# The gather indices of the node passes are copied by ScalarE instead of GpSimd in a graph network kernel

### Which function is being tuned?

```python
x = _layernorm(x + _L0_gnn_ref(x, ...))   # mean over edges, @ W_l.T, + x @ W_r.T, relu, + x
x = _layernorm(x + _L1_gnn_ref(x, ...))   # two relational layers: segment sums + x @ root + bias
x = _layernorm(x + _L2_gnn_ref(x, ...))   # x @ W + b, then mean over edges
x = _layernorm(x + _L3_gnn_ref(x, ...))   # a GCN layer, then a GAT layer with softmax over edges
```

### What does the change do?

The copy of a batch's six indices leaves GpSimd's queue. ScalarE does it as a new first stage, `stage_index`, four batches ahead (BSLOTS = 4), once the slot is free; GpSimd waits for the slot and for the index. All loops stay.

```diff
@@ GpSimd @@
                     def gather(i, s, n, pp, r):
                         pool.wait_ge(batch_done[s].sem, batch_done[s].at(i))
-                        pool.nop(nofuse=True)
-                        pool.tensor_copy(ends[0:pp, s, 0:r], o.ends[0:pp, bass.ds(n * R, r)]).then_inc(idx_ready[s].sem, 1)
                         pool.wait_ge(idx_ready[s].sem, idx_ready[s].at(i + 1))
                         pool.nop(nofuse=True)
                         for q in range(r):
@@ ScalarE @@
+                    def stage_index(i, s, n, pp, r):
+                        act.wait_ge(batch_done[s].sem, batch_done[s].at(i))
+                        act.copy(ends[0:pp, s, 0:r], o.ends[0:pp, bass.ds(n * R, r)]).then_inc(idx_ready[s].sem, 1)
+
                     if not norm:
-                        batches(act, (2, copy_out), (0, relu), (0, store))
+                        batches(act, (BSLOTS, stage_index), (2, copy_out), (0, relu), (0, store))
                     elif matrix is None:
-                        batches(act, (1, deviate), (0, normalise), (0, store))
+                        batches(act, (BSLOTS, stage_index), (1, deviate), (0, normalise), (0, store))
                     else:
-                        batches(act, (3, copy_out), (1, deviate), (0, normalise), (0, store))
+                        batches(act, (BSLOTS, stage_index), (3, copy_out), (1, deviate), (0, normalise), (0, store))
```

### What did one profiled run look like?

One profiled execution on the slowest core, in us unless ns is written; L12 is line 12 of the kernel. 1 busy time (PEld: TensorE's weight loads), 2 busy tenths in 40 slices (PEclk: granted clock), 3 DMA queues, 4 the chain that ended last, 5 costly groups with the idle time before them and its releaser, 6 DMA issues. The chain is left out here.

```text
span 7762.3 us, 118126 instructions
## 1 busy us (share of the span) xinstructions
PE 4682.2 (60%) x20832; PEld 3211.5 (41%) x20832; DVE 4674.4 (60%) x14919; ACT 2802.3 (36%) x7598; POOL 5215.6 (67%) x5383
## 2 busy tenths in 40 slices
PE   5654453597888978889899890000287700006888
PEld 1211111376765667766566670000166600004555
DVE  7655554776777844478677664553355444545766
ACT  0233121474554323333355672335333300153444
POOL 0477676276777867778677676776666577676654
PEclk9655555698998999999999995555589955557998
DMA  1000000266884468754699766776677633367887
GB/s 17 6 2 2 6 2 8 69 195 227 274 269 143 140 208 270 267 169 140 230 354 351 249 194 232 271 267 192 186 251 249 229 100 100 106 203 255 296 294 255
DMA packets 568698, 1411.74 MB, mean 182 GB/s; under 512 B 166037, under 2 KB 324434, under 8 KB 568642
## 3 DMA queue, kind: packets, MB, share of 16 engines
q0 software_dynamic: 215840, 524.84, 23.8%
q1 hardware_dynamic: 296066, 578.31, 22.2%
q10 hardware_dynamic: 56736, 308.03, 10.1%
HBM read 940.06 MB, written 470.69 MB: 182 GB/s over the span
## 5 line engine op out<-in xcount | busy, mean ns | idle before, releaser
L1093 POOL DMA_INDIRECT in_n<-seg_d,ends_n x1955 | 2030.4, 1039 | 777.2 <-issue 495.1
L1137 ACT COPY xT_n<-ps_n 128x512 f32<-128x512 f32 x975 | 509.0, 594 | 1908.4 <-PE ps_n L1112 1904.7
L1124 PE MATMUL ps_n<-w_g,xT_n 128*128 128x256 f32 x3128 | 891.7, 430 | 134.5 <-DVE u_n L1217 134.0
L1124 PE MATMUL ps_n<-w_root,xT_n 128*128 128x256 f32 x3128 | 839.6, 410 | 95.1 <-DVE u_n L1214 94.9
L1150 ACT ACTIVATE u_n<-u_n,scale_n 128x256 f32<-128x256 f32 x1564 | 796.3, 595 | 2.1 <-ACT u_n L1150 1.9
L797 POOL DMA_INDIRECT rows_e<-x,gidx_e x600 | 608.0, 1013 | 229.8 <-issue 152.2
L1124 PEld LDWEIGHTS ps_n<-w_g,xT_n 128*128 128x128 f32 x3128 | 616.7, 209 | 277.1 <-issue 150.3
L980 PE MATMUL ps_e<-acc_e,carry_d 128*128 128x260 f32 x10 | 4.6, 546 | 1143.5 <-DVE acc_e L900 871.7
L1214 DVE TENSOR_TENSOR u_n<-ps_n,in_n 128x512 f32<-128x512 f32 x588 | 402.9, 685 | 482.1 <-DMA in_n<-seg_d,ends_n 461.9
L1124 PEld LDWEIGHTS ps_n<-w_root,xT_n 128*128 128x128 f32 x3128 | 586.1, 199 | 224.1 <-issue 94.9
L610 POOL DMA_INDIRECT sorted_lo<-outrec_lo,to_lo x400 | 391.9, 980 | 323.3 <-ACT to_lo L548 302.0
(11 more groups left out here) (355 smaller groups left out, 9806.8 us busy)
## 6 DMA issues: line engine op xcount, KB each, us to landing
in_n<-x SPq DMA_DIRECT2D x195, 768.0 KB
seg_d<-acc_e SPq DMA_DIRECT2D x800, 130.0 KB
in_n<-x SPq DMA_DIRECT2D x130, 780.0 KB
x<-u_n ACTq DMA_DIRECT2D x130, 768.0 KB
y<-u_n ACTq DMA_DIRECT2D x130, 768.0 KB
in_n<-y SPq DMA_DIRECT2D x130, 768.0 KB
x<-u_n ACTq DMA_DIRECT2D x65, 780.0 KB
in_n<-in_x_dram SPq DMA_DIRECT2D x65, 768.0 KB
```

What stands on the lines that cost most here:

```text
L1093: pool.indirect_dma_start(out=inp[s][0][0:pp, q, :], out_offset=None, in_=ins[0][0][:, :], in_offset=bass.IndirectOffsetOnAxis(ap=ends[0:p ...
L1124: last = pe.matmul(out_ps[0:pp, g, q * D:(q + 1) * D], xT[:, s % 2, g, z:z + pp], matrix[:, c, :], start=(bias is None and c == 0), stop=( ...
L1137: last = act.copy(xT[:, s % 2, g, 0:m * D], turn_ps[:, g, 0:m * D])
```

### What were the times without the change?

| what | value |
|---|---|
| median of three runs | 7755.18 us |
| the profiled execution, its own span | 7762.3 us |
| busy: PE / DVE / ACT / POOL | 4682.2 / 4674.4 / 2802.3 / 5215.6 us |
| n0, copies of indices in 1800 to 2300 us | 57 |
| n1, in 2800 to 3300 us | 57 |
| n2, in 3800 to 4300 us | 56 |
| n3, in 4700 to 5200 us | 57 |
| n4, in 5550 to 6100 us | 57 |
| VectorE busy in 500 us of n0 / n1 / n3 | 389.79 / 224.55 / 265.69 us |
| TensorE busy in 500 us of n0 / n1 / n3 | 411.24 / 416.20 / 0.00 us |

### What did the forecast say?

GpSimd's queue was taken to bound n0, n1 and n3, TensorE n2, and a slot loop over two batches n5. The terms summed as 7755 - 150 - 15 + 300 = 7890 us, range 7770 to 8000.

### Faster or slower?

The kernel now needs 2.5% more time.

The kernel after the change takes 7946.39 us (7942.18 to 7955.51, four runs) against 7755.17 us: ratio 1.0253, with a 95% interval of 1.0238 to 1.0267. The profiled execution has a span of 7940.4 us, 178.1 us more than before.

What follows compares the result with a forecast made beforehand.

Steps and rivals of the forecast that it cites:

- GpSimd paces n0, n1 and n3, and each gains 0.75 us a batch: n0, n1, n3: without the copy and 0.54 us of gap, 66 batches in each of three passes gain 150 us.
- VectorE and TensorE below 83% busy in n1 and n3: n1 and n3: these engines have room, so the passes run at the pace of GpSimd, as n0 does.
- n2 gains nothing: n2: TensorE is busy 498.85 of 500 us at full clock, so no gain is expected.
- n4 gains 15 us: n4: it waits a little for slots, and is given a gain of 15 us.
- n5 loses 300 us: n5: the late copy costs 4.5 us more per batch in a loop spanning two batches, 66 x 4.5 = 300 us.
- lowered to 9 us for the mean: n5: the copy comes 12 us late in the trace; TensorE at its higher clock would make it about 9.
- The way to the other side: n5: gathers have slack, only a third of the delay returns, 100 us; kernel 7690 us; faster by over 0.2% given 0.15.

### Why was the prediction right?

**The main cause.** The kernel is 178 us longer in its profiled execution because n5 loses 321.6 us, where the copy of the gather indices comes late, against 155.1 us won in n0 to n3; n4 loses another 13.7. In n5 the index of a freed slot waits behind ScalarE's earlier work (copy_out, which itself waits for TensorE, then deviate, normalise and the store). The time from a slot's release to its first gather went from 1.08 to 13.88 us. It is a step of a loop that spans two batches (release, gathers, join, combine, release), which grew from 21.46 to 31.72 us. With GpSimd copying again in n4 and n5 alone the kernel took 7615.43 us, and n5 665.3 us against 664.3 before. With VectorE copying in n5 at the moment of release it took 7613.26 us, n5 660.9 us. So neither the move off GpSimd nor a hop between engines costs time; the place in ScalarE's order does.

**GpSimd paces n0, n1 and n3, and each gains 0.75 us a batch: 150 us forecast, 153.8 measured** (52.5 + 56.4 + 44.9: 0.80, 0.85 and 0.68 us a batch). In n0 the copy of 0.23 us and the 0.54 us of extra gap went, and the first gather of a batch came to follow the previous one after 0.30 us. The waits that were added to ScalarE's queue are not seen here: in n0 a slot's index is copied 7.1 us before the first gather in the mean, and of GpSimd's idle time in 500 us of n0 only 0.9 us is put down to the index. The prediction put VectorE and TensorE below 83% busy in n1 and n3; TensorE was at 83.2% in n1, which changes nothing in the reading.

**n2 gains nothing: forecast 0, measured 1.3 us.** TensorE was busy 498.85 of 500 us at a granted clock of 1.00 (2.4 GHz), and is busy 400.00 of 400 us after. The DMA engines' share was 0.98 and 1.00, so which of the two would bind alone stays open.

**n4 gains 15 us: wrong in sign, 13.7 us lost.** I took its short waits for slots as something that a faster hand-off would shorten, and did not place the copy in ScalarE's order for this pass. It stands there behind a copy_out, and the relu and the store of an earlier batch, as the timeline of n4 after the change shows:

```profile
5715.65 0.88 DVE L1219 SCALAR_TENSOR_TENSOR u_n<-ps_n,dinv,b_g 128x256 f32<-128x256 f32 x2 [0.85 <-PE ps_n L1122]
...
5716.04 1.56 ACT L1135 COPY xT_n<-ps_n 128x512 f32<-128x512 f32 x3 [6.94 <-PE ps_n L1110]
...
5717.48 1.51 ACT L1158 ACTIVATE u_n<-u_n 128x1536 f32<-128x1536 f32 x1
5719.19 0.34 ACTq L1163 DMA_DIRECT2D y<-u_n  x1
5719.67 0.20 ACT L1154 COPY ends_n<-ends_d 128x6 int32 x1 [0.68 <-ACT u_n L1158]
5720.69 1.00 POOL L1091 DMA_INDIRECT in_n<-seg_d,ends_n  x1 [2.97 <-issue]
```

VectorE has combined the slot's batch at 5716.53, the index is copied at 5719.67, and GpSimd is idle 2.97 us. In the mean over 52 batches the first gather came 2.06 us after the end of combine before the change and 2.57 us after it, against 1.08 and 13.88 us in n5, and n4's loss is as small. With GpSimd copying again in n4 and n5, n4 took 601.9 us against 600.7 before.

**n5 loses 300 us: mechanism right, size near, 321.6 measured.** The forecast said that the index would wait behind ScalarE's work and that half of its delay would return in each batch. It had the order of ScalarE's stages, the wait for TensorE in front of them and the two batches of the loop. The mis-sized term is the delay. It was read as 12 us in one sample and lowered to 9 us for the mean, with TensorE taken at its higher clock; it is 12.8 us (13.88 less 1.08), so the lowering had no basis in the mean. The trace before already had the larger part of it: from a slot's release to ScalarE's deviate for the same batch it took 7.60 us in the mean, with normalise (3.05 us) and the store still to come. From deviate to the first gather it takes 5.08 us after the change. Of the 12.8 us the loop grew by 10.3, because the other steps got shorter: the landing from 4.42 to 3.08 us, join to release by 0.8, the six gathers by 0.3. In 500 us of n5 the DMA engines' share fell from 0.86 to 0.57 and TensorE's granted clock from 0.92 to 0.78, while its busy time fell from 453 to 373 us. Before and after (columns as for n2):

```profile
7100.00:7600.00 500.00, 453.25 (x1978) 296.70 (x1978) 347.06 (x1174) 222.22 (x476) 305.73 (x331) 0.92 0.86 299
```

```profile
7100.00:7600.00 500.00, 372.74 (x1321) 233.02 (x1321) 228.84 (x786) 151.44 (x341) 190.92 (x192) 0.78 0.57 202
```

That the lighter load on the DMA engines made the landing shorter is an inference. Release to deviate grew from 7.60 to 8.79 us, and that is where the clock can enter; how much of the 1.2 us is the clock's was not isolated. Half of 10.3 us is 5.1 us per batch in the middle of the pass; over 66 batches 321.6 us are 4.9, against 4.5 forecast. That the two lie so close is partly luck: the delay was taken too short (9 us for 12.8) and its return too full (all of it, where 80% came back). The true delay with a full return would have given 66 x 6.4 = 422 us. In the sum the 22 us by which n5 was forecast too low and the 29 us by which n4 was missed make up most of the 56 us between 7890 and 7946.39.

**The loop over two batches was tested twice.** With the copy moved ahead of normalise in n5 the first gather came 4.22 us earlier and the loop shrank by 2.52 us, 1.26 per batch; the kernel took 7876.29 us with n5 at 906.5 us, 79.4 us less than after the change and short of the 128 us that half of 3.9 us per batch would give. With the join one batch ahead of combine instead of two the loop was longer, 37.8 us against 31.72, but spanned three batches, 12.6 us a batch against 15.9, and the kernel took 7730.13 us with n5 at 775.9 us, the first gather still 15.82 us behind the release. The loop was not the only limit in these two, as the join waited for the gathers in 30 and 31 of 52 batches.

**The way to the other side, n5 with slack that swallows two thirds of the delay, was not taken.** 80% of the delay came back in the loop (10.3 of 12.8 us), and the join waited for the gathers in every batch looked at.

The Trainium skill says in "PSUM — Partial Sum Buffer", section "Engine vs sequencer instructions", that the queues of ScalarE, VectorE and GpSimd are strictly first in, first out. The trace of n5 after the change agrees: ScalarE stood idle 6.89 us ahead of copy_out while a copy behind it had had its slot free for most of that time.

### What carries over to other kernels?

Taking a small job off a saturated engine pays only if the engine that receives it reaches the job in time for the one that needs the result. What counts is what stands ahead of it in that engine's order, waits included, not the 0.2 us that it takes. Price a late hand-off pass by pass: find the loop that a buffer slot makes, add up its steps, and divide the added delay by the number of batches that the loop spans; where another engine leaves slack the delay is free, as in n2, where the first gather waited 1.3 us and the pass was no longer; where the loop binds most of it returns, here 80% of 12.8 us, and 60% of the 4.22 us by which the copy ahead of normalise brought the gather forward. A receiver worth trying is the engine that produces the event waited for, as VectorE in n5 (7613.26 us); the other way is to leave the job where it was in that pass (7615.43 us with GpSimd copying in n4 and n5).

### What did the runs show of the hardware?

The hand-off of indices cost the same whoever made the copy. In the timeline of n5 before, GpSimd's own copy started at 7312.50 and its first gather at 7313.53, 1.03 us later. After the change ScalarE copied at 7318.47 and the gather started at 7319.50, again 1.03 us. The means over 52 batches of n5 are 1.03 us in both traces. A hand-off across engines was no dearer here than one on GpSimd itself.

A gather's row ends long before its data are there. In n5 the join started 4.42 us after the end of the sixth gather in the mean before the change and 3.08 us after it. The first figure can hold a wait for VectorE too, but over the 33 of 52 batches in which VectorE stood idle for the gathers it is 4.4 us as well, and after the change VectorE did so in all 52. The Trainium skill says in "Perfetto Trace Analysis", section "DMA Instruction — SWDGE (GPSIMD)", that the profiled end of such an instruction is the end of descriptor generation, not of the movement; these gaps agree.
